# Two-layer gated cross-attention kernel: order of turns and ranks, root rounds on GpSimd, an earlier setup

### What does this kernel compute?

```python
x = x + tanh(g_xattn[0]) * L0_xattn(layernorm(x), ctx, mask, ...)
x = x + tanh(g_ffn[0])   * L0_ffn(layernorm(x), ...)   # F = 704, top 1 of 8 experts, and a shared expert
x = x + tanh(g_xattn[1]) * L1_xattn(layernorm(x), ctx, ...)
x = x + tanh(g_ffn[1])   * L1_ffn(layernorm(x), ...)   # F = 512, top 2 of 8 experts, and a shared expert

def L0_xattn(text, audio, masks):            # layer one
    t, a = layernorm(text) * g1 + b1, layernorm(audio) * g2 + b2
    q, k, v = t @ Wq + bq, a @ Wk + bk, a @ Wv + bv
    w = softmax(where(masks == 0, -1e9, q @ k.T / 16))
    return layernorm(w @ v) * g3 + b3

def L1_xattn(bert, knowledge):               # layer two
    w = softmax((bert @ w1.T + b1) @ knowledge.T / 16)
    return concat(bert, w @ knowledge) @ w2.T + b2
```

### What does the change do?

1. **Sooner turns** (both layers): PE turns x first, and a new semaphore, `xt_turned`, lets ACT copy it to `tT` before the context is turned. The waits for the context (`normed`, `raw_in`) now stand behind the turns of x.
2. **Ranks behind back**: after chunk (1, 0), `back` comes first and `ranks` second, in both layers.
3. **Root rounds on GpSimd** (layer one alone): the two Newton rounds are eight POOL operations (`roots`), each waiting for the one before; DVE's guess releases them and `nmr` waits for them. Layer two keeps them on DVE.
4. **Later offset addition** (layer one): the addition for batch b (from 6 on) waits for DVE's update of x for batch b-6 (`x_done`), which stands in the same round of the loop, and it comes after `roots` in POOL's list.
5. **Setup of layer two sooner**: it stands ahead of the last `back` of `shared_late`; its wait `setup_act` moves to the start of attention two, and the wait `shared_read` to the first product of x with the output weights. ACT runs one Exp at the end of its setup of layer two (`exp_first`).

The diff, without the declarations of the new semaphores and of `exp_first`:

```diff
--- before.py
+++ after.py
...
@@ -683,6 +688,7 @@
                     for h in range(2):
                         nc.scalar.copy(a.w2T[:, 2 * h:2 * h + 2], ps[:, 1 + h, :].rearrange("p (k d) -> p k d", k=KD)
                                        ).then_inc(a.setup_act.sem, 1)
+                    nc.scalar.activation(exp_first[0:T], c0[0:T], ACT.Exp)
 
@@ -694,7 +700,7 @@
                         load_expert(act, l, 4 * e, B[l.n].weights_in)
                     b = i + 2
                     if has(b):
-                        act.wait_ge(a.turned.sem, a.turned.at(b + 1))
+                        act.wait_ge(a.xt_turned.sem, a.xt_turned.at(b + 1))
                         if due(b):
@@ -711,6 +717,7 @@
                                        ).then_inc(a.xnT_ready.sem, 1)
                     b, v = i + 2, (u + 2) % 4
                     if has(b):
+                        act.wait_ge(a.turned.sem, a.turned.at(b + 1))
                         if due(b - 1):
@@ -948,10 +955,11 @@
                                 ps[:, 1 + c // 2, (c % 2) * D + r * P:(c % 2) * D + (r + 1) * P],
                                 a.w2_r[:, r, c * P:(c + 1) * P], ident)
                     ins.then_inc(a.setup_pe.sem, 1)
-                    pe.wait_ge(a.setup_act.sem, a.setup_act.at(3))
 
             def attention(l):
                 a = A[l.n]
+                if l.n == 1:
+                    pe.wait_ge(a.setup_act.sem, a.setup_act.at(3))
 
@@ -982,14 +990,15 @@
                     b, v = i + 2, (u + 2) % 4
                     if has(b):
                         pe.wait_ge(a.xt_ready.sem, a.xt_ready.at(b + 1))
+                        for k in range(KD):
+                            ins = nc.tensor.transpose(ps[:, 2, k * T:(k + 1) * T], a.xt[0:T, v % 2, k * P:(k + 1) * P],
+                                                      ident[0:T, 0:T])
+                        ins.then_inc(a.xt_turned.sem, 1)
                         if l.n == 0:
                             pe.wait_ge(a.normed.sem, a.normed.at(b + 1))
                         if l.n == 1:
                             landed = a.raw_in[b % KV1]
                             pe.wait_ge(landed.sem, landed.at(32 * (b // KV1 + 1)))
-                        for k in range(KD):
-                            nc.tensor.transpose(ps[:, 2, k * T:(k + 1) * T], a.xt[0:T, v % 2, k * P:(k + 1) * P],
-                                                ident[0:T, 0:T])
                         if due(b):
@@ -1044,6 +1053,8 @@
                                 pe.wait_ge(a.final_read.sem, a.final_read.at(i - 1))
                             if due(b):
                                 pe.wait_ge(a.xpart_read.sem, a.xpart_read.at(b))
+                            else:
+                                pe.wait_ge(B[0].shared_read.sem, B[0].shared_read.at(NB))
                             for k in range(KD):
@@ -1168,11 +1179,11 @@
                 for g in range(1, l.early):
                     for c in range(l.FC):
                         chunk(l, g, c)
-                        if (g, c) == (1, 0):
-                            ranks(l)
                         if (g, c) == (l.early - 1, l.FC - 1):
                             return
                         back(l, *last)
+                        if (g, c) == (1, 0):
+                            ranks(l)
                         if (g, c) == (2, 1):
@@ -1199,6 +1210,9 @@
                         pe.wait_ge(m.y_ready.sem, m.y_ready.at(l.tiles))
                     if c:
                         back(l, g, c - 1)
+                if l.n == 0:
+                    pe.wait_ge(m.mid_ready.sem, m.mid_ready.at(NB // GT * l.FC))
+                    setup(LAYERS[1])
                 back(l, g, l.FC - 1)
@@ -1284,10 +1298,8 @@
                     pe.wait_ge(m.late_in.sem, m.late_in.at(16 * DMAS[0]))
                 run_tiles(pe, l, body, 0)
 
+            setup(LAYERS[0])
             for l in LAYERS:
-                setup(l)
-                if l.n:
-                    pe.wait_ge(B[0].shared_read.sem, B[0].shared_read.at(NB))
                 attention(l)
@@ -1355,7 +1367,7 @@
 
                     def newton(n):
 
-                        if not roots:
+                        if not roots or l.n == 0:
                             return
@@ -1424,7 +1436,10 @@
                         dve.nop(nofuse=True)
                         v_.bn_stats(bn[0:T, 3], a.cross[0:T, u % 2]).then_inc(own.sem, own.one())
                     if roots:
-                        dve.wait_ge(chain.sem, chain.total())
+                        if l.n == 0:
+                            dve.wait_ge(a.root_ready.sem, a.root_ready.at(i - FIRST))
+                        else:
+                            dve.wait_ge(chain.sem, chain.total())
                         v_.scalar_tensor_tensor(nmr[:, w1, :], mv[:, w1, 0:5, 0], -1.0, rstd[:, w1, 0:5],
@@ -1485,8 +1500,11 @@
 
 
                     dve.wait_ge(own.sem, own.total())
-                    v_.tensor_scalar(guess.bitcast(I32), uvar.bitcast(I32), -0.5, float(0x5f1ffff9), ALU.mult,
-                                     ALU.add).then_inc(chain.sem, chain.one())
+                    ins = v_.tensor_scalar(guess.bitcast(I32), uvar.bitcast(I32), -0.5, float(0x5f1ffff9), ALU.mult, ALU.add)
+                    if l.n == 0:
+                        ins.then_inc(a.guess_ready.sem, 1)
+                    else:
+                        ins.then_inc(chain.sem, chain.one())
 
@@ -1847,7 +1865,29 @@
             def attention(l):
                 a = A[l.n]
 
+                def roots(i):
+
+                    own = Steps(a.root_own)
+                    own.n = 7 * (i - FIRST - 1)
+                    pool.wait_ge(a.guess_ready.sem, a.guess_ready.at(i - FIRST))
+                    for n in range(2):
+                        dst = rstd[:, (i - FIRST - 1) % 2, :] if n else guess
+                        g_.tensor_tensor(newt, guess, guess, ALU.mult).then_inc(own.sem, own.one())
+                        pool.wait_ge(own.sem, own.total())
+                        g_.tensor_tensor(newt, newt, uvar, ALU.mult).then_inc(own.sem, own.one())
+                        pool.wait_ge(own.sem, own.total())
+                        g_.tensor_scalar(newt, newt, -ROOT[n][0], ROOT[n][1], ALU.mult, ALU.add).then_inc(own.sem, own.one())
+                        pool.wait_ge(own.sem, own.total())
+                        ins = g_.tensor_tensor(dst, newt, guess, ALU.mult)
+                        if n == 0:
+                            ins.then_inc(own.sem, own.one())
+                            pool.wait_ge(own.sem, own.total())
+                        else:
+                            ins.then_inc(a.root_ready.sem, 1)
+
                 def body(i, u):
+                    if l.n == 0 and FIRST < i <= NB + 3:
+                        roots(i)
                     b = i + 3
@@ -1855,6 +1895,8 @@
                         if l.n == 0 and isinstance(b, int) and b == 0:
                             pool.wait_ge(a.setup_dve.sem, a.setup_dve.at(2))
                         pool.wait_ge(a.xt_ready.sem, a.xt_ready.at(b + 1))
+                        if l.n == 0 and b >= 6:
+                            pool.wait_ge(a.x_done.sem, a.x_done.at(b - 5))
                         g_.tensor_tensor(tile_of(xs, b), tile_of(xs, b), offset[0:T], ALU.add
```

5 lines of the change are left out of this document (added).

### What does the profiler show before the change?

One profiled execution on the slowest core, in us unless ns is written; L12 is line 12 of the kernel. 1 busy time (PEld: TensorE's weight loads), 2 busy tenths in 40 slices (PEclk: granted clock), 3 DMA queues, 4 the chain that ended last, 5 costly groups with the idle time before them and its releaser, 6 DMA issues.

```text
span 846.1 us, 12672 instructions
## 1 busy us (share of the span) xinstructions
PE 815.4 (96%) x3840; PEld 576.5 (68%) x3840; DVE 377.3 (45%) x1417; ACT 290.7 (34%) x689; POOL 170.3 (20%) x201
## 2 busy tenths in 40 slices
PE   7999999999999999999989999999999999999996
PEld 6777786666676766766668888865656666666653
DVE  3789988472222222222356666559421112112117
ACT  2677775331122222222134555532122222222220
POOL 4111101222012222211101111022213333332310
PEclk9999999999999999999999999999999999999999
DMA  7467568202100101010275473500101111111118
GB/s 199 117 191 198 181 189 310 94 0 104 31 26 29 35 26 38 26 32 13 78 194 195 161 243 131 172 24 1 31 23 41 50 44 45 50 44 43 45 36 251
DMA packets 51515, 79.15 MB, mean 94 GB/s; under 512 B 8086, under 2 KB 34204, under 8 KB 51452
## 3 DMA queue, kind: packets, MB, share of 16 engines
q1 hardware_dynamic: 25936, 37.91, 15.0%
q10 hardware_dynamic: 19612, 24.92, 9.0%
q0 software_dynamic: 5904, 15.51, 6.2%
HBM read 65.44 MB, written 12.88 MB: 93 GB/s over the span
## 4 chain that ended last, share of the span: by engine, by line
PE 74%; DVE 5%; DMA 2%; issue 1%; ACT 1%; SPq 0%; DVEq 0%; POOLq 0%; ACTq 0%
PE ps L1243 26%; PE ps L1265 14%; PE ps L1127 7%; PE ps L1157 6%; PE ps L1276 4%; PE ps L967 2%; PE ps L1087 2%; PE ps L1019 2%; PE ps L1048 2%; PE ps L1054 2%; PE ps L1219 1%; PE ps L1010 1%; DMA work<-returned 1%; PE ps L997 1%; PE ps L1095 1%
## 5 line engine op out<-in xcount | busy, mean ns | idle before, releaser
L1243 PE MATMUL ps<-expert_weights,work 128*128 x280 | 126.1, 593 | 0.3 <-issue 0.3
L1243 PE MATMUL ps<-expert_weights,layer_constants 128*128 x336 | 103.1, 460 | 0.4 <-issue 0.4
L1243 PEld LDWEIGHTS ps<-expert_weights,work 128*128 128x128 f32 x280 | 50.5, 190 | 50.8 <-issue 50.8
L1243 PEld LDWEIGHTS ps<-expert_weights,layer_constants 128*128 128x128 f32 x336 | 62.2, 190 | 31.9 <-issue 0.7
L1773 DVE TENSOR_TENSOR work<-work,ps 128x512 f32<-128x512 f32 x35 | 24.1, 687 | 131.5 <-PE ps L1243 131.5
L1265 PEld LDWEIGHTS ps<-expert_weights,work 128*128 128x128 f32 x280 | 53.1, 190 | 22.7 <-issue 17.3
L1265 PE MATMUL ps<-expert_weights,work 128*128 x280 | 66.2, 379 | 0.8 <-ACT work L869 0.8
L1858 POOL TENSOR_TENSOR x_stream<-x_stream,layer_constants 112x256 f32<-112x256 f32 x32 | 25.0, 780 | 196.5 <-DVE expert_weights L1435 185.8
L1915 POOL DMA_INDIRECT returned<-work,ints x35 | 34.5, 987 | 137.0 <-PE ps L1219 117.0
L1265 PE MATMUL ps<-expert_weights,xn_turned 128*128 x252 | 61.9, 387 | 0.0
L869 ACT COPY work<-ps 128x512 f32<-128x512 f32 x35 | 20.5, 586 | 107.1 <-PE ps L1276 107.1
(11 more groups left out here) (320 smaller groups left out, 1436.0 us busy)
## 6 DMA issues: line engine op xcount, KB each, us to landing
expert_weights<-in_L_ffn_W_dram ACTq DMA_DIRECT2D x24, 512.0 KB, 5.0
work<-in_ctx_dram SPq DMA_DIRECT2D x32, 336.0 KB
expert_weights<-in_L_ffn_w_eDF_dram ACTq DMA_DIRECT2D x8, 704.0 KB, 5.3
expert_weights<-in_L_ffn_w_eDF_dram SPq DMA_DIRECT2D x8, 704.0 KB, 8.9
xn_rows<-expert_weights ACTq DMA_DIRECT2D x32, 112.0 KB, 2.9
work<-returned SPq DMA_DIRECT2D x16, 224.0 KB, 5.1
expert_weights<-mask_rows SPq DMA_DIRECT2D x16, 164.1 KB, 3.8
expert_weights<-in_L_ffn_w_eFD_dram ACTq DMA_DIRECT2D x4, 640.0 KB, 7.4
```

What stands on the lines that cost most here:

```text
L1243: ins = mm(ps[:, 2 * half + h, 0:l.FH], m.gT[:, u % 2, k], w.rearrange("p a f -> p (a f)"), start=(k == 0), stop=(k == KD - 1))
```

### What were the times without the change?

| | us |
|---|---|
| three runs | 847.15, 849.15, 849.22 (median 849.15) |
| the profiled execution, its own time | 847.85 |
| its span, first to last instruction | 846.1 |
| busy in it: PE / DVE / ACT / POOL | 815.4 / 377.3 / 290.7 / 170.3 |

### What was expected?

DVE narrowly bounds layer one's steady loop; PE works 815.4 of 846.1 us. Terms -5.0 + 2.0 - 1.0 + 0.8 - 3.0 - 1.0 = -7.2 gave 840.65 from the profiled 847.85, 841.95 from the median; 840.5 taken, range 835 to 846.5.

### Faster or slower?

Faster: a run takes 1.2% less time than it did.

The changed kernel took 838.73 us (median of 835.96, 838.73 and 839.42) against 849.15 before: a ratio of 0.9878, interval 0.9853 to 0.9904. The forecast was 840.5, the range 835 to 846.5. The profiled execution took 839.42, its span is 837.7 against 846.1.

The account below looks back on a forecast made before the run.

Parts of the forecast that it names:

- part 1: Layer one's steady loop: root rounds leave DVE, whose period falls to 6.3, so PE's 6.55 becomes the bound: -5.0 us.
- The step on POOL: One dependent root operation on GpSimd: 0.35 us taken, 0.15 to 0.53 possible; eight make a hidden 2.8 us chain.
- 0.36 a body: Layer one's steady loop: DVE's x update falls from 0.84 to 0.48 us once the addition waits for it.
- part 2: Drain of layer one: roots queue behind POOL's `middle` product and delay `nmr`: +2.0 us, bounds 0 and +7.
- 1.5 more in each of three bodies: Drain of layer one: extra cost in us if the root chain on POOL takes 4.3 us.
- Rival A: POOL's root chain sets `nmr`, at 0.53 a step; slower, 852.8 us; decides from 0.48 a step; chance 0.11.
- part 3: Fill: sooner turns remove PE's waits for ACT's copy of the turned x: -1.0 us, bounds 0 and -2.1.
- part 4: Layer one, ranks behind back: chunk (1,1) waits for DVE's reading of ranks, dispatch starts later: +0.8 us.
- part 5: Entry to layer two: setup, turns and table load sooner remove 3.8 us of waits, 0.8 kept for table load: -3.0.
- part 6: Layer two, ranks behind back: back fills PE's idle 2.05 us, DVE gains 0.99: -1.0 us, bounds -2.2 and +0.7.
- B: POOL's steps lengthen DVE operations beside them in layer one's steady loop, saving 1.2 not 5.0: 844.4 us, chance 0.17.
- C: Ranks behind back saves nothing in layer two, costs 1.2 in layer one; entry gives 2.0 only: 843.0 us, chance 0.12.

Follow-up runs that it names:

- e4: Kernel before with only the root rounds on GpSimd and the later addition: 843.12 us, ratio 0.9944.
- e10: Changed kernel without the addition's wait for DVE's update of x (`x_done`): 840.72 us, ratio 0.9915.
- e7: Changed kernel with four extra multiplications by one in the GpSimd root chain, 12 steps in place of 8: 846.29 us, one run.
- e8: Changed kernel with eight extra multiplications by one in the GpSimd root chain, 16 steps in place of 8: 872.46 us, one run.
- e11: Kernel before with only back ahead of ranks, in both layers: 849.35 us, ratio 1.0020.
- e12: Kernel before with only layer two's setup ahead of the last back and the early Exp: 847.07 us, ratio 0.9984.
- e1: Changed kernel with ranks ahead of back again in both layers: 838.25 us, ratio 0.9889.
- e2: Changed kernel with ranks ahead of back again in layer one alone: 840.67 us, ratio 0.9910.
- e3: Kernel before with only the sooner turns: 846.55 us, ratio 0.9976.
- e5: Changed kernel with ranks ahead of back again, and layer two's group 1 results moved into the middle of DVE's dispatch chain: 835.56 us, ratio 0.9852.

### Why was the prediction right, point by point?

- **Root rounds (part 1, -5.0): right.** -4.6 in the steady loop, shown apart by e4, which also gives -1.1 in the fill, where the forecast counted nothing. The step on POOL was put at 0.35 and is 0.28; the two bounds, 0.15 and 0.53, held. One saving on DVE was put too high: the distance from guess to mask reduction fell from 0.42 to 0.22, by 0.20 and not 0.30, which PE's period hid. The rule of the Trainium skill (GPSIMD Engine Reference, section 4.1 Engine selection) that speaks against the move gave by estimate a step of 0.5: the trace has 0.28, against 0.20 of DVE's pitch for the same work, 1.4 times and not twice, and it was covered anyway.
- **The place of the addition was a term of its own**: 0.36 a body by the prediction, 0.27 shown by e10, since PE's period (6.50, against 6.37 for DVE alone) hides the rest.
- **Drain (part 2, +2.0): mechanism right in part, size off.** +1.2 in the sum, 1.85 against roots on DVE there. The chain sets `nmr` as forecast, but the roots queue behind POOL's product in two of the four bodies only; in the others its own length is enough. The step that failed is "1.5 more in each of three bodies" for a longer chain: e7 and e8 show 4.2 for 1.1 us and 12.5 for 2.2. Rival A's price in the drain (6.5) was too low, and its point of decision, 0.48 a step (3.9 us of chain), probably too high: at 12 steps, 3.4 us, the one execution was only 1.6 us below the profiled one of before.
- **Turns (part 3, -1.0): the waits went as forecast, but the stage moved by 4.5.** At like pace the turns are worth 0.2 to 1.1 (five executions with them against e4 alone). The prediction read the 2.02 us of eight products behind a wait as given. It is PE's pace, and other executions had another.
- **Ranks in layer one (part 4, +0.8): wrong.** +1.24 without the clock (e11), +2.8 with it. The chunk's wait of 0.78 alone was forecast as 0.55; that a wait here is followed by half clock was considered in layer two only, and is the mis-sized term: 4.94 against 3.24 to 3.25 behind the same wait without it (e7, e10, e11), 1.7.
- **Entry (part 5, -3.0): right**, -3.1, of which e12 shows 2.7 for setup and Exp; the kept 0.8 for the table load is the remaining wait of 0.57.
- **Ranks in layer two (part 6, -1.0): wrong.** The sentence "DVE gains its 0.99" failed: DVE's chain from its first dispatch operation to the results' end took 32.3 us before (566.48 to 598.82) and 32.5 after (556.90 to 589.45). The 0.99 went, but POOL's products of the shared expert held up four of its operations by some 3.3 us in all, before three by some 2.2. The order is worth nothing (e1, e2, e11). The +1.2 is the place of the clock's fall: before, it came at ranks, where PE had this time to spare, and now it came at the end of the chain, where it has not. The prediction had this as a bound, +0.7. The order did not put it there: e1, e3 and e12, with ranks first, had it at the end as well.
- **Rivals.** B did not come: the bn_stats took 1.07 beside POOL's steps. C was right that ranks save nothing in layer two and cost about 1.2 in layer one (1.24 without the clock's fall), wrong at the entry. The rule on the locked port pair (Trainium skill, SBUF — State Buffer, section "SBUF: two separate sides") agrees with e10's 0.84, with the 0.94 in layer two, and with the bn_stats, which read one tensor, not being held. One input alone is no safe sign in this kernel: the 112x35 operation above has one and took 0.96.

The forecast time was thus hit with errors of -3.5 and +4.2 in single terms, with about -2 in fill and drain and -0.6 in the rest. Of these the first is in part chance: the same instructions gave 27.4 to 28.1 in other executions. So is the clock's part of the second, which fell elsewhere or not at all in others.

### What carries over to other kernels?

Moving a chain of small dependent operations to an idle engine pays where its release and its reader lie far apart, and in this kernel the place to price it was the loop's drain (and its fill), where that distance shrinks first. A wait removed in front of a stage that another engine's chain sets came back at the end of that stage; look for what stands in that engine's list between the chain's end and the result that is waited for. Compare kernels by stages between the same instructions: totals of this kernel spread by several us for reasons that have no edit in them.

### What did the runs show of the hardware?

- GpSimd took 0.20 us for an operation on 128x6 elements of two inputs, and a dependent one started 0.28 after its start.
- A small DVE operation beside a large one of POOL lasted until POOL's was done: 0.94 in place of 0.16 (112x7, two inputs) and 0.96 in place of 0.18 (112x35, one input) beside POOL products of 1.13. Three bn_stats beside POOL's steps took 1.07, as without them (1.06).
- The same wait of PE is followed by half clock in some executions and not in others: behind 0.78 to 0.79 us at ranks of layer one the chunk took 4.94 (after, e8) or 3.24 to 3.25 (e7, e10, e11); behind 2.04 to 2.05 at ranks of layer two the back product took 3.54 (before) or 1.93 (e1, e3, e5, e12); behind 2.37 to 2.38 at its end 3.10 to 3.67 in eight executions (3.52 after) and 1.98 in one (e11).
- The granted clock of the profile reads 1.00 where the trace has no record of it: in the kernel before the records begin at 33.60, and from 28 to 30, read as 1.00, eight products took 2.02, about as long as under 0.50 in e1 (1.89). The length of a known product is the safer sign.
